# A fused two-layer network: 12 warm-up steps instead of 16 in the recurrence, its check made on the chunk ends in place, and the first unit of y transposed ahead of the flag

### What is the reference?

```python
Vt = V.T
def step(yt, wx_t):                      # wx_t: normalised input projection, 64 channels
    yt = jax.nn.sigmoid(wx_t + yt @ Vt)
    return (yt, yt)
y0 = jnp.zeros((B, H))                   # B = 32 sequences, T = 1024 steps, H = 64
_, ys = jax.lax.scan(step, y0, jnp.swapaxes(Wx, 0, 1))
...
t = t + recurrence(layer_norm(t))        # then the second convolution layer
```

### What does the change do?

The warm-up has 12 steps and not 16. The check compares the ends that the sweep left with the warm-up's ends, each still in its own place, in two halves of 256 columns, and takes the maximum of the absolute differences in the reduction itself; the copies of the ends into `found` and `start`, the squaring and the memset of `found` are gone from the first sweep, and the copies are made at the beginning of a rerun. TensorE transposes the first unit of y right after the sweep, before it sums the verdict, and only a rerun transposes it once more. The diff, cut to its core:

```diff
@@ conv_project
+    def turn_first(pe, turned):
+        for i in range(R):
+            ins = pe.transpose(ty[:, i * P:(i + 1) * P], parts[1][:, :, i], ident[:])
+        ins.then_inc(turned, 1)
...
         def turn_y(u):
-            if not parts or not u.real:
+            if not parts or not u.real or u.n == 0:
                 return
@@ scan
-    WARM = 16
+    WARM = 12
...
-    CHECKS = 5
+    CHECKS = SH + 2
+    ends = wx[:, STEPS - 1:P:STEPS, :]
...
     def sweeps(...):            # runs once; the rerun loop stands in an If on the flag
+            if last:            # inside that If, behind the loop
+                last()
@@ scan, tensor
+        def compare(sweep):
+            pe.wait_ge(check, (sweep + 1) * CHECKS)
+            pe.matmul(pc, worst[:], ones_col[:], start=True, stop=True).then_inc(counted, 1)
+
         def run(sweep):
+            pe.wait_ge(started, 1)
+            sweep_steps(step, sweep)
+            pe.wait_ge(y_made, (WARM + STEPS) * LANES)
+            turn_first(pe)
+            compare(sweep)
...
-        sweeps(pe, run, run)
+        sweeps(pe, run, again_run, last=lambda: turn_first(pe, turned_again))
@@ scan, vector
-        dve.memset(found, 0.0).then_inc(zeroed, 1)
         dve.wait_ge(y_made, WARM * LANES)
         hand_on(start, ring[:, (WARM - 1) % 2]).then_inc(started, 1)
...
+        def compare(sweep, before):
+            at = sweep * CHECKS
+            for sh in range(SH):
+                dve.wait_ge(y_made, (sweep * STEPS + (WARM + STEPS - 1)) * LANES + (sh + 1) * LANES // SH)
+                dve.tensor_tensor(gap[:, sh, :], ends[:, sh, :], before[:, sh, :], ALU.subtract).then_inc(check, 1)
+            dve.wait_ge(check, at + SH)
+            dve.tensor_reduce(worst[:], gap, AX.XY, ALU.max, apply_absolute_value=True).then_inc(check, 1)
+            dve.wait_ge(check, at + (SH + 1))
+            dve.tensor_scalar(worst[:], worst[:], CLOSE, None, ALU.is_gt).then_inc(check, 1)
+            dve.wait_ge(counted, sweep + 1)
+            dve.tensor_scalar(again[0:1, :], pc, 0.5, None, ALU.is_gt).then_inc(again_made, 1)
+
         def run(sweep):
             sweep_steps(step, sweep)
-            dve.wait_ge(zeroed, 3)
-            dve.wait_ge(y_made, (sweep * STEPS + (WARM + STEPS)) * LANES)
-            hand_on(found, wx[:, STEPS - 1:P:STEPS, :]).then_inc(check, 1)
-            at = sweep * CHECKS
-            dve.wait_ge(check, at + 1)
-            dve.tensor_tensor(gap, found, start, ALU.subtract).then_inc(check, 1)
-            dve.wait_ge(check, at + 2)
-            dve.tensor_tensor(gap, gap, gap, ALU.mult).then_inc(check, 1)
-            dve.wait_ge(check, at + 3)
-            dve.tensor_reduce(worst[:], gap, AX.XY, ALU.max).then_inc(check, 1)
-            dve.wait_ge(check, at + 4)
-            dve.tensor_scalar(worst[:], worst[:], CLOSE * CLOSE, None, ALU.is_gt).then_inc(check, 1)
-            dve.tensor_copy(start, found).then_inc(started, 1)
-            dve.wait_ge(counted, sweep + 1)
-            dve.tensor_scalar(again[0:1, :], pc, 0.5, None, ALU.is_gt).then_inc(again_made, 1)
+            compare(sweep, ring[:, (WARM - 1) % 2])
```

More of the change, by code:

```diff
@@ L243, in _ @@
         sp.dma_start(pack_out, packed_out).then_inc(pack_out_in, 16)
+    def turn_first(pe, turned):
+        for i in range(R):
+            ins = pe.transpose(ty[:, i * P:(i + 1) * P], parts[1][:, :, i], ident[:])
+        ins.then_inc(turned, 1)
     if before:
-        before(m, block, b_stage[:].rearrange("p q h n i c -> p (q h n i c)"), pv)
+        before(m, block, b_stage[:].rearrange("p q h n i c -> p (q h n i c)"), pv,
+               lambda pe, turned=y_turned: turn_first(pe, turned))
     @block.sync
@@ L1213, in _, with scan @@
             act.activation(primed[:], numbers[:, 0:1], ACT.Sigmoid)
-def scan(nc, m, block, room, banks, vt, wx, scale, shift, wx_dram):
+def scan(nc, m, block, room, banks, turn_first, vt, wx, scale, shift, wx_dram):
     STEPS = 64
@@ L1226, in scan @@
     W = SH * N
-    start, found, gap = (room[:, k * W:(k + 1) * W].rearrange("p (s i) -> p s i", s=SH) for k in range(3))
+    start, kept, gap = (room[:, k * W:(k + 1) * W].rearrange("p (s i) -> p s i", s=SH) for k in range(3))
     ring = room[:, 3 * W:5 * W].rearrange("p (q s i) -> p q s i", q=2, s=SH)
@@ L1235, in scan @@
     saved = [m.sem(f"saved{q}") for q in range(STEPS // SAVE)]
-    restored, passed = m.sem("restored"), m.sem("passed")
+    restored, passed, turned_again = m.sem("restored"), m.sem("passed"), m.sem("turned_again")
     RESTORED = STEPS // SAVE * SH * 16
-    CHECKS = 5
+    CHECKS = SH + 2
+    ends = wx[:, STEPS - 1:P:STEPS, :]
     def lane(q):
@@ L1253, in sweep_steps, with sweeps @@
             step(sweep * STEPS + (WARM + k), k, here, last)
-    def sweeps(eng, run, again_run, sets_flag=False):
+    def sweeps(eng, run, again_run, sets_flag=False, last=None):
         run(0)
@@ L1282, in _, with again_run @@
         warm_steps(step)
+        def compare(sweep):
+            pe.wait_ge(check, (sweep + 1) * CHECKS)
+            pe.matmul(pc, worst[:], ones_col[:], start=True, stop=True).then_inc(counted, 1)
         def run(sweep):
+            pe.wait_ge(started, 1)
[3 more added lines that the diff above has]
+            compare(sweep)
+        def again_run(sweep):
             pe.wait_ge(started, sweep + 1)
             sweep_steps(step, sweep)
-            pe.wait_ge(check, (sweep + 1) * CHECKS)
-            pe.matmul(pc, worst[:], ones_col[:], start=True, stop=True).then_inc(counted, 1)
-        sweeps(pe, run, run)
+            compare(sweep)
+        sweeps(pe, run, again_run, last=lambda: turn_first(pe, turned_again))
     @block.vector
@@ L1333, in again_run @@
         def again_run(sweep):
+            dve.tensor_copy(kept, ends)
+            hand_on(start, ends).then_inc(started, 1)
             dve.wait_ge(restored, sweep * RESTORED)
             dve.sem_inc(passed, 1)
-            run(sweep)
-        sweeps(dve, run, again_run, sets_flag=True)
+            sweep_steps(step, sweep)
+            compare(sweep, kept)
+        sweeps(dve, run, again_run, sets_flag=True, last=lambda: dve.wait_ge(turned_again, 1))
     @block.scalar
@@ L1376, in again_run @@
         def again_run(sweep):
+            sp.wait_ge(started, sweep + 1)
+            sp.sem_inc(passed, 1)
             for b in range(STEPS // SAVE):
@@ L2052, in build @@
             conv(1, t1, t2, None, parts=(t0, big),
-                 before=lambda m, block, room, banks: scan(nc, m, block, room, banks, vt, big, scale, shift, wx_dram))
+                 before=lambda m, block, room, banks, turn_first: scan(nc, m, block, room, banks, turn_first, vt, big, scale, shift, wx_dram))
         experts(nc, "ex", t2, a["expert_pack"], a["expert_select"], out, ident, numbers)
```

### Where does the old version spend its time?

The page is one execution under the profiler, slowest core; times in us unless marked ns, Lnnn a source line. Parts: engine busy times, 40 slices in busy tenths (PEclk is TensorE's granted clock), DMA queues, the critical chain, the costliest instruction groups (busy, mean ns, idle before and its releaser), DMA issues. The chain is left out here.

```text
span 1831.4 us, 38162 instructions
## 1 busy us (share of the span) xinstructions
PE 1597.8 (87%) x10716; PEld 1043.2 (57%) x10716; DVE 1402.7 (77%) x4523; ACT 1200.4 (66%) x2952; POOL 1009.2 (55%) x1722
## 2 busy tenths in 40 slices
PE   6999989897859979789999989996859999999997
PEld 3444458775745567655555577875744444444442
DVE  7999840455969978799999811567859999999985
ACT  6999956332749978568888844335756666666641
POOL 6888840244767700067777710456855666666642
PEclk9999999999989989889999999999958999999999
DMA  4787774688995373058987764888965666666642
GB/s 147 203 218 211 199 212 119 197 277 283 314 317 163 114 271 153 11 169 232 256 245 230 219 196 131 276 268 288 377 193 157 188 185 183 188 184 187 174 139 81
DMA packets 387912, 373.41 MB, mean 204 GB/s; under 512 B 155040, under 2 KB 303264, under 8 KB 385696
## 3 DMA queue, kind: packets, MB, share of 16 engines
q1 hardware_dynamic: 334368, 302.23, 55.7%
q10 hardware_dynamic: 53376, 69.22, 11.1%
HBM read 186.80 MB, written 150.99 MB: 184 GB/s over the span
## 5 line engine op out<-in xcount | busy, mean ns | idle before, releaser
L584 PE MATMUL cp_pv<-conv_weight,cp_zt 64*128 64x320 f32 x2048 | 364.1, 464 | 34.0 <-DVE cp_b_stage L366 24.5
L1578 DVE TENSOR_TENSOR ex_xe<-ex_spread,ex_xd 128x1024 f32<-128x1024 f32 x256 | 301.0, 1217 | 28.9 <-PE ex_spread L1860 28.9
L364 DVE SCALAR_TENSOR_TENSOR a_res<-cp_pv,cp_mask,cp_sig 128x64 f32<-128x64 f32 x1024 | 263.7, 321 | 46.7 <-ACT cp_sig L523 38.4
L523 ACT ACTIVATE cp_sig<-cp_pv 128x384 f32<-128x384 f32 x512 | 243.1, 490 | 70.6 <-PE cp_pv L584 65.2
L584 PEld LDWEIGHTS cp_pv<-conv_weight,cp_zt 64*128 64x128 f32 x2048 | 175.2, 186 | 166.1 <-issue 142.5
L1876 PE MATMUL ex_po<-ex_xe,ex_expert 128*64 128x512 f32 x1024 | 251.2, 612 | 0.0
L794 PE MATMUL cp_pv<-a_res,cc_room 128*128 128x256 f32 x896 | 209.2, 384 | 20.5 <-DMA cc_room<-b_scratch 17.5
L503 ACT ACTIVATE cp_xn<-cp_x,cp_lift,cp_rstd 128x64 f32<-128x64 f32 x512 | 195.7, 438 | 32.5 <-POOL cp_lift L449 32.5
L794 PEld LDWEIGHTS cp_pv<-a_res,cc_room 128*128 128x128 f32 x896 | 170.6, 196 | 45.4 <-DMA cc_room<-b_scratch 26.0
L906 POOL TENSOR_TENSOR cc_p<-cc_p,cc_room 128x512 f32<-128x512 f32 x64 | 104.1, 1626 | 146.7 <-DVE cc_room L875 144.9
L1723 ACT ACTIVATE ex_xn<-ex_x,ex_lift,ex_rstd 128x64 f32<-128x64 f32 x480 | 171.5, 429 | 8.6 <-POOL ex_lift L1643 8.6
(11 more groups left out here) (212 smaller groups left out, 3283.6 us busy)
## 6 DMA issues: line engine op xcount, KB each, us to landing
gate_scratch<-cp_sig SPq DMA_DIRECT2D x128, 256.0 KB, 2.8
cc_room<-b_scratch SPq DMA_DIRECT2D x128, 256.0 KB, 3.1
ex_xd<-ex_xt SPq DMA_DIRECT2D x256, 128.0 KB, 2.7
b_scratch<-cp_b_stage SPq DMA_DIRECT2D x120, 256.0 KB, 3.9
cp_x<-in_x SPq DMA_DIRECT2D x64, 256.0 KB, 3.4
cc_room<-gate_scratch ACTq DMA_DIRECT2D x64, 256.0 KB, 4.2
cc_p<-in_x SPq DMA_DIRECT2D x64, 256.0 KB, 4.5
after_conv<-cc_p ACTq DMA_DIRECT2D x64, 256.0 KB, 3.8
```

What stands on the lines that cost most here:

```text
L364: dve.scalar_tensor_tensor(a_res[:, h, :, row], bank[:, h, 3 * C:4 * C], mask_sb[:, h, row:row + 1], sig[u.mod(2)][:, 0, h, i, :], ALU.mul ...
L523: act.activation(sig[u.mod(2)][:, :, :, i, :].rearrange("p k h c -> p h k c"), pv[slot(u, i)][:, :, 0:3 * C].rearrange("p h (k c) -> p h k ...
L584: pe.matmul(pv[slot(u, i)][:, h, 0:COLS], zt[u.mod(2)][half, i * P:(i + 1) * P], weight[half, :], start=True, stop=True).then_inc(v_made, 1)
L1578: dve.tensor_tensor(xe[u.mod(2)][:, :, h, :].rearrange("p e (i t) -> p e i t", t=P)[:, :, i::2, :], spread[:, 2 * k:2 * k + 2, :].rearrang ...
```

### What were the times without the change?

| | |
|---|---|
| median of 3 runs | 1831.16 us (1826.32 to 1834.92) |
| profiled execution, its own time | 1833.2 us |
| profiled execution, span in the trace | 1831.4 us |
| granted TensorE clock, mean over the span | 0.963 |
| PE busy | 1597.8 us (87%) |
| DVE busy | 1402.7 us (77%) |
| ACT busy | 1200.4 us (66%) |
| POOL busy | 1009.2 us (55%) |

### Faster or slower?

Change in run time: -0.49%.

| | before | after |
|---|---|---|
| median of 20 runs each | 1830.82 us (1822.02 to 1843.06) | 1820.34 us (1812.13 to 1829.85) |
| ratio of after to before | | 0.9951, 95% interval 0.9933 to 0.9968 |
| profiled execution, its own time | 1833.2 us | 1812.13 us |
| profiled execution, span | 1831.4 us | 1810.0 us |

A forecast was written before the change was run, and what follows sets the result against it. The prediction took the recurrence, alone on the path, as the bound: 5.4 us (warm-up steps) + 2.0 (check) + 1.2 (wait after the flag) = 8.6 us saved, 0.47%, giving 1822.5 us, 8 times in 10 between 1817.5 and 1827.5.

The forecast's parts named there:

- four warm-up steps: Recurrence before the sweep: removing four steps at 1.34 us each saves 5.4 us; the slow start stays.
- the sweep of 64 steps: Sweep after the warm-up: the forecast sum has no term for any change in its length.
- last sigmoid to flag: Check behind the sweep's last sigmoid: the second term, 2.0 us saved.
- flag to first addition: VectorE behind the flag: the third term, 1.2 us saved by transposing the first unit of y before the flag.
- The path: The recurrence stands alone before the second layer, so what leaves it leaves the total, almost us for us.
- The steps: Warm-up in steady state: a step starts every 1.34 us.
- The stores: Start of the sweep: beginning 5.4 us earlier should still find its first slice stored, with about 8 MB moved beside the warm-up.
- The check: Behind the last sigmoid: old check 3.10 us to the threshold, new one 1.09 us, a half-width subtraction and the reduction.
- The early transposes: First unit of y: four transposes of 1.15 us fit beside the check; VectorE's 1.27 us wait goes, 4.5 us jump stays.
- The rerun: Twelve steps too few, so a second whole sweep runs: about 1915 us, held unlikely; 0.04 for slower by over 0.5%.

### Why was the prediction right, and where its terms were off?

The prediction was 1822.5 us, with the largest chance on a change within half a per cent. Measured were 1820.34 us and a ratio of 0.9951, 0.49% faster with an interval of 0.32% to 0.67%: inside its range, on the edge between its two likely outcomes. That the ratio's 9.0 us lie so near the 8.6 us of its sum is in part luck: in the traces the stretch that the sum is about gained 7.6 us.

The main cause of the gain is the four warm-up steps that are gone from a chain of dependent steps with nothing beside it. Each is worth 1.34 us. With 24 steps more the way to the sweep grew by 32.15 us and the kernel was 1.27% slower than the one before (0.87% to 1.66%); with 12 steps for 16 as the only change the kernel took 0.9970 of the time (0.9945 to 0.9996), and in its trace the stretch was 4.3 us shorter: 5.1 in the warm-up, less 0.4 in the sweep and 0.4 behind the flag.

In the traces before and after, the stretch from the first warm-up sigmoid to VectorE's first addition of y went from 119.32 to 111.74 us, 7.6 us, where the sum had said 8.6:

| term | predicted | trace before to after |
|---|---|---|
| four warm-up steps | 5.4 us | 5.1 us (21.83 to 16.71) |
| the sweep of 64 steps | no change | 0.5 us lost (86.12 to 86.62) |
| last sigmoid to flag | 2.0 us | 2.0 us (3.64 to 1.66) |
| flag to first addition | 1.2 us | 1.0 us (5.75 to 4.76) |

- **The path.** The prediction held that whatever leaves this stretch leaves the total, almost us for us. The traces agree: the stage behind it took 286.62 us before and 286.47 after. The totals agree within an interval of 6 us, which can't show it closer.
- **The steps.** The period, 1.34 us a step, was right. In the changed kernel the clock rose 2.4 us after the first warm-up sigmoid and in the kernel before 1.8 us after it, so that the third step came 1.53 us after the second and not 1.34; that is most of the missing 0.3 us.
- **The stores.** The prediction held that a sweep that begins 5.4 us earlier still finds its first slice stored. It did: the first sigmoid of the sweep came 1.99 us after the warm-up's last, and 1.98 us before. The reason given was looser than it read: of the 8 MB that moved beside the warm-up about 2.5 MB were loads (ten transfers for the second layer), which leaves an estimated 5.7 MB of stores before (356 GB/s over 23.0 us, less the loads) and 3.5 MB in the changed kernel (358 GB/s over 16.7 us), still more than the 2 MB of the first slice. With the stores over before the sweep began (36 steps) every eighth step still cost its extra 0.06 us.
- **The sweep, which the sum left out.** "No change" is the step that failed, by half a microsecond. The granted clock, 1.00 over the whole sweep before, was at half (1.2 GHz) from 665.8 to 669.2 us in the changed kernel. The fall came 1.8 us behind the end of the pause of 1.8 us in which TensorE waits for the hand-on of the ends, and the third and fourth steps came 1.78 and 1.65 us after their predecessors. That costs 0.75 us; one step of 1.67 us, which the 16-step kernels have late in the sweep and the others don't, is 0.3 us back. The pause itself was there before. With the 12 steps alone, and with 12 steps and late transposes, the clock fell 2.0 and 0.4 us behind the pause; with 36 steps 0.1 us behind it; with 16 steps, old or new check, it didn't fall. So in six traces the fall goes with the length of the warm-up. Whether the length sets it, or the time between the clock's rise and the pause (19.2 and 19.3 us where it didn't fall, 11.4 to 13.5 and 45.9 us where it did), stays open. The changed kernel around the fall, cut at the end of the pause, the fall and the rise (columns as in the stage tables):

```profile
664.05:665.81 1.76, 1.49 (x11) 1.30 (x11) 1.13 (x4) 0.76 (x3) 0.00 (x0) 1.00 1.02 428
665.81:669.23 3.42, 3.42 (x18) 3.42 (x17) 2.64 (x8) 2.78 (x9) 0.00 (x0) 0.50 1.01 426
```

- **The check.** The prediction took 3.1 us for the old check and 1.1 us for the new one. Counted from the last sigmoid's end it is 1.21 to 1.23 us to the threshold in all four kernels that have the new check, against 3.21 in both that have the old one: 0.1 us more on either side, and the difference of 2.0 us as predicted. The four early transposes beside it took 0.85 us, where the prediction had their 1.15 us from half clock.
- **The early transposes.** The prediction had VectorE wait 1.27 us for the first unit's transposes, which TensorE began as soon as it was out of its jump, and counted 1.2 of it as saved, with 4.5 us of jump left. Now VectorE waits only for its own jump, and that took 4.76 us, so the saving was 1.0 us. Between the two kernels of 16 steps it was 1.25 us, and between the two of 12 steps with the new check 1.5 us. The size moves because TensorE's time from flag to its first transposes moves: 4.48 us before, 4.60 after, 4.80, 4.91, 5.04 and 5.34 in the others (the kernels without the early transposes begin there with the first unit's, the rest with the second's), while VectorE needed 4.5 to 4.8 us where nothing else held it.
- **The rerun.** The strongest way to be slower was a rerun of the sweep after too short a warm-up, near 1915 us. None of the 20 runs, at most 1829.85 us, had room for one.

Half a per cent is about what the untouched stages differ by from trace to trace: the part ahead of the recurrence took between 646.35 and 655.15 us in six traces of six kernels. The 1.4 us between the 7.6 us of the traces and the 9.0 us of the ratio lie within the ratio's interval, and the runs can't say whether they are real.

What follows the flag's write is now the largest cost left behind the sweep, 4.8 us (loading the flag and the jump over the rerun) in which the engines compute next to nothing. The DMA view of the changed kernel between 753.4 and 758.0 us shows only fetches of instructions (columns: packets, MB, share of 16 engines):

```profile
q14 instruction: 3, 0.02, 1.5%
q8 instruction: 1, 0.02, 1.5%
```

The Trainium skill, in "Runtime: NRT & Kernel Launch", section "Instruction fetch mechanics", says that a taken branch to code outside the window already loaded makes the engine fetch the target first. The four packets in this stretch agree with that; that the engines waited for them is inferred, as no run moved the target closer. The section "Control Flow Timing" of the Trainium skill's "Advanced Engine Details and Errata" gives about 108 ns for a compare-and-branch; from the flag's write to the first instruction behind it these traces have 4.5 to 5.3 us. That stretch also holds the load of the flag, and no run separates the parts; as the price of the whole it is the measurement that counts.

### What carries over to other kernels?

In a chain of dependent steps with nothing beside it, count the steps, multiply by the period that the trace shows, and expect that much of the total; then look at the granted clock behind each pause in the chain, as here a pause that came four steps earlier went with a loss of half a microsecond. Work that an engine will need first behind a jump is best done ahead of it, on an engine that waits there anyway: here it cost nothing (0.43 us from threshold to flag with it and without), and the next engine starts when its own jump ends. For a gain of half a per cent compare the stretch that changed in the two traces, not the spans.

### What did the runs show of the hardware that was not expected?

- A pause of TensorE of 1.8 us was followed by 3.4 us at half clock in four traces (12 and 36 warm-up steps) and by none in two (16 steps), though the pause was 1.78 us in all six. The fall came 0.1 to 2.0 us behind the pause's end.
- TensorE's time to get past the same jump varied from 4.48 to 5.34 us between the six builds, and was 4.60, 4.80 and 5.34 us in three that differ only in their 12, 16 and 36 warm-up steps ahead of it. With 36 it stopped again for 2.5 us behind the third transpose that followed. The instruction fetches don't tell the two apart. Here is the DMA view of that kernel from 790.9 to 800.0 us, then that of the changed kernel from 753.4 to 762.6 us, where TensorE didn't stop; the counts are the same, and the cause of the stop stays open:

```profile
q8 instruction: 2, 0.03, 2.2%
q14 instruction: 5, 0.04, 1.7%
```

```profile
q8 instruction: 2, 0.03, 1.5%
q14 instruction: 5, 0.04, 1.4%
```
